# First attention sum: three tiles move to PSUM, and ScalarE's round is put in another order

**Profile.** How to read it: one execution, slowest core, us unless ns; L and a number is a source line. 1 busy time by engine, 2 the same in 40 slices (tenths; PEclk the granted TensorE clock), 3 DMA queues, 4 the chain that set the end, 5 groups by cost and what they waited for, 6 DMA issues and landing times. The chain is left out here.

```text
span 4747.9 us, 82711 instructions
## 1 busy us (share of the span) xinstructions
PE 3500.8 (74%) x18822; PEld 2815.3 (59%) x18822; DVE 2650.5 (56%) x8500; ACT 1355.3 (29%) x4722; POOL 3336.3 (70%) x3373
## 2 busy tenths in 40 slices
PE   4999999999488888888758988889977433334333
PEld 2555555555477777777748877778863333333333
DVE  6677667665356566666665666666555333333332
ACT  4444444443344444444432222222222000000000
POOL 4777777776577777777527777777741777777776
PEclk8999999999555555555565555555558555555555
DMA  4555454441343333433312223332225222222222
GB/s 94 111 105 99 88 88 88 88 91 28 106 99 100 100 101 100 97 100 98 68 39 60 74 72 77 81 86 60 55 72 195 53 51 51 51 51 52 51 51 57
DMA packets 489982, 378.46 MB, mean 80 GB/s; under 512 B 307216, under 2 KB 442170, under 8 KB 486443
## 3 DMA queue, kind: packets, MB, share of 16 engines
q0 software_dynamic: 106496, 184.24, 17.5%
q1 hardware_dynamic: 383272, 192.14, 16.9%
HBM read 327.50 MB, written 33.83 MB: 76 GB/s over the span
## 5 line engine op out<-in xcount | busy, mean ns | idle before, releaser
L1193 POOL DMA_INDIRECT gat_row<-tab,gat_index x832 | 850.0, 1022 | 296.3 <-issue 222.0
L1193 POOL DMA_INDIRECT mlp_row<-tab,mlp_index x832 | 841.6, 1012 | 308.1 <-issue 241.0
L1193 POOL DMA_INDIRECT rel_row<-tab,rel_index x832 | 817.5, 983 | 283.7 <-issue 236.9
L1193 POOL DMA_INDIRECT att_row<-tab,att_index x832 | 802.3, 964 | 265.1 <-issue 250.0
L1564 PE MATMUL rel_ps_sum<-rel_row,rel_hot 128*128 128x128 f32 x1664 | 426.0, 438 | 658.5 <-DMA rel_row<-tab,rel_index 636.3
L1564 PEld LDWEIGHTS rel_ps_sum<-rel_row,rel_hot 128*128 128x128 f32 x1664 | 370.5, 328 | 714.6 <-DVE rel_hot L1587 396.3
L1791 PE MATMUL gat_ps_sum<-gat_row,gat_hot 128*128 128x136 f32 x1664 | 441.6, 446 | 179.4 <-ACT gat_sums L1740 128.9
L1986 PE MATMUL att_ps_sum<-att_row,att_hot 128*128 128x136 f32 x1664 | 443.1, 446 | 121.2 <-DVE acc L1496 116.9
L1791 PEld LDWEIGHTS gat_ps_sum<-gat_row,gat_hot 128*128 128x128 f32 x1664 | 387.6, 330 | 194.4 <-ACT gat_hot L1734 123.1
L1496 DVE TENSOR_TENSOR acc<-acc,rel_ps_sum 128x128 f32 x416 | 119.6, 287 | 678.6 <-PE rel_ps_sum L1564 648.7
L1986 PEld LDWEIGHTS att_ps_sum<-att_row,att_hot 128*128 128x128 f32 x1664 | 379.2, 324 | 196.9 <-DVE acc L1496 192.4
(11 more groups left out here) (275 smaller groups left out, 6092.6 us busy)
## 6 DMA issues: line engine op xcount, KB each, us to landing
mlp_aim<-in_dst SPq DMA_DIRECT2D x416, 128.0 KB
gat_aim<-in_dst SPq DMA_DIRECT2D x416, 128.0 KB
mlp_row<-in_edge_attr SPq DMA_DIRECT2D x416, 64.0 KB
tab<-n_stage SPq DMA_DIRECT2D x25, 1024.0 KB
mlp_row<-tab,mlp_index POOLq DMA_INDIRECT x832
gat_row<-tab,gat_index POOLq DMA_INDIRECT x832
att_row<-tab,att_index POOLq DMA_INDIRECT x832
rel_row<-tab,rel_index POOLq DMA_INDIRECT x832
```

What stands on the lines that cost most here:

```text
L1193: gp.indirect_dma_start(rows[n][b][:, t, :], None, tables[n], bass.IndirectOffsetOnAxis(index[b][:, n, t:t + 1], axis=0)).then_inc(s_g[b], 16)
```

**Old kernel.**

- Median of 3 runs: 4735.3 us (4725.31 to 4736.79)
- Profiled execution, its own time: 4749.68 us
- Its span: 4747.9 us
- Share of the span busy: TensorE, VectorE, ScalarE, GpSimd: 74%, 56%, 29%, 70%
- Mean granted TensorE clock: 0.647 of full speed
- First attention, middle stretch 1500 to 2100 us: 438 of its 832 gathers, 109 of its 208 blocks
- ... TensorE clock there (stretches of 150 us): 0.51 to 0.52

**Reference program.**

```python
xp = (x @ W).reshape(N, H, F)
e = _elu(s_src[src] + s_tgt[tgt], ELU_ALPHA)
m = jax.ops.segment_max(e, tgt, num_segments=N)
ex = jnp.exp(e - m[tgt])
denom = jax.ops.segment_sum(ex, tgt, num_segments=N)
alpha = ex / denom[tgt]
msg = alpha[:, :, None] * xp[src]
out = jax.ops.segment_sum(msg, tgt, num_segments=N)
```

**Modification.** Four things, all in the first attention:

- The fades are still computed in SBUF (`faded`), and VectorE copies them into a PSUM bank before they are used. The faded accumulator row is written to PSUM (`kept`) rather than back to the accumulator, and the addition reads it there.
- TensorE writes the lanes in their final order, through a strided view of the PSUM bank. The scan reads the scores from PSUM; ScalarE copies the node numbers alone.
- TensorE's `lanes` waits for VectorE's second step over the lanes of the group before, and not for ScalarE's copy.
- ScalarE's round: `lay` keeps lag 0, all other stages have 4 more, and `keep_sum`, `measure_gap` and `make_hot` stand ahead of the stages that act once in 8 blocks.

```diff
-            def to_lanes(k, n, b, q):
                 act.wait_ge(s_lane, n + 1)
                 ge(act, s_top, n)
-                for bank, to in ((p_loc, lane_loc), (p_e, lane_e)):
-                    ins = act.copy(in_lane(to), bank[0:LANES, :].rearrange("l (h t p) -> l h t p", h=2, p=P))
-                ins.then_inc(s_laned, 1)
+                act.copy(lane_loc, p_loc[0:LANES, :]).then_inc(s_laned, 1)
...
-            pipeline(act, [(0, lay), (0, bring_tgt), (4, at_end(bring_local)), (5, at_end(fifth_exp)),
-                           (6, at_end(to_lanes)), (9, at_end(weight)), (14, measure_gap), (15, make_hot), (19, keep_sum), (21, at_end(fade_exp))], WIDE)
+            pipeline(act, [(0, lay), (4, bring_tgt), (23, keep_sum), (18, measure_gap), (19, make_hot),
+                           (8, at_end(bring_local)), (9, at_end(fifth_exp)), (10, at_end(to_lanes)), (13, at_end(weight)),
+                           (25, at_end(fade_exp))], WIDE)
...
             def lanes(k, n, b, q):
-                ge(pe, s_laned, n)
+                ge(pe, s_run, 3 * n - 1)
...
-                    pe.matmul(p_loc[0:LANES, t * P:(t + 1) * P], local[:, side(b), t].rearrange("p i h -> p (i h)"), g.ident[:],
+                    pe.matmul(in_lane(p_loc[0:LANES, :])[:, t // HALF_TILES, t % HALF_TILES, :], local[:, side(b), t].rearrange("p i h -> p (i h)"), g.ident[:],
...
-                v.tensor_tensor(joined[:, :, 1:HALF], node[:, :, 1:HALF], node[:, :, 0:HALF - 1],
+                v.tensor_tensor(joined[:, :, 1:HALF], far[:, :, 1:HALF], node[:, :, 0:HALF - 1],
...
-                v.tensor_tensor_scan(lane_run, same[:, 0:BLOCK], lane_e, 0.0, ALU.mult, ALU.max).then_inc(s_run, 1)
+                v.tensor_tensor_scan(lane_run, same[:, 0:BLOCK], p_e[0:LANES, :], 0.0, ALU.mult, ALU.max).then_inc(s_run, 1)
...
             def scale(k, n, b, q):
                 v.wait_ge(s_fade, n + 1)
+                v.tensor_copy(fade[:, side(b)], faded[:, side(b)]).then_inc(s_shown, 1)
+                v.wait_ge(s_shown, n + 1)
...
-                    v.tensor_tensor(split, split, fade[:, side(b), 0, i].unsqueeze(2).broadcast_to([P, H, f + 1]),
+                    v.tensor_tensor(kept.rearrange("p (h f) -> p h f", h=H), split,
+                                    fade[:, side(b), 0, i].unsqueeze(2).broadcast_to([P, H, f + 1]),
                                     ALU.mult).then_inc(s_mul, 1)
                     v.wait_ge(s_mul, n + 1)
-                    v.tensor_tensor(there, there, sums[:, side(b), i, 0:W].unsqueeze(1), ALU.add).then_inc(s_acc, 1)
+                    v.tensor_tensor(there, kept.unsqueeze(1), sums[:, side(b), i, 0:W].unsqueeze(1), ALU.add).then_inc(s_acc, 1)
```

More of the change, by code:

```diff
@@ L1615, in softmax_sum @@
         lane = g.TMP[0:LANES].rearrange("p a f -> p (a f)")
-        lane_loc, lane_e, lane_run, lane_top, lane_mark = (lane[:, n * BLOCK:(n + 1) * BLOCK] for n in range(5))
+        lane_loc, lane_run, lane_top, lane_mark = (lane[:, n * BLOCK:(n + 1) * BLOCK] for n in range(4))
         same = lane[:, 5 * BLOCK:6 * BLOCK + 1]
@@ L1619, in softmax_sum @@
         most = c.sb("most", [P, 2 * GROUP + 1, H])
-        fade = c.sb("fade", [P, 2, 2, 2 * GROUP, H])
+        faded = c.sb("fade", [P, 2, 2, 2 * GROUP, H])
         fifth = c.sb("fifth", [P, 1])
-        p_t, p_wgt = c.ps("t"), c.ps("wgt")
+        p_t, p_wgt, p_fade = c.ps("t"), c.ps("wgt"), c.ps("fade")
+        fade = p_fade[:, 0:2 * 2 * 2 * GROUP * H].rearrange("p (s o i h) -> p s o i h", s=2, o=2, h=H)
+        kept = p_fade[:, 512 - W:512]
         wgt = p_wgt[:, 0:TILES * LANES].rearrange("p (t i h) -> p t i h", t=TILES, h=H)
@@ L1627, in softmax_sum @@
         (s_ix, s_init, s_hot_t, s_tgt, s_t, s_low, s_fifth, s_e, s_loc, s_lane, s_laned, s_run, s_top, s_back, s_less,
-         s_wgt, s_msg, s_hot, s_sum, s_kept, s_most, s_arg, s_fade, s_part, s_scaled, s_mul, s_acc, s_gap) = (
+         s_wgt, s_msg, s_hot, s_sum, s_kept, s_most, s_arg, s_fade, s_part, s_scaled, s_mul, s_acc, s_gap, s_shown) = (
             c.sem(n) for n in ("ix init hot_t tgt t low fifth e loc lane laned run top back less wgt msg hot sum kept "
-                               "most arg fade part scaled mul acc gap").split())
+                               "most arg fade part scaled mul acc gap shown").split())
         block = c.block()
@@ L1743, in fade_exp @@
                 act.wait_ge(s_arg, n + 1)
-                act.activation(fade[:, side(b)], fade[:, side(b)], ACT.Exp).then_inc(s_fade, 1)
-            pipeline(act, [(0, lay), (0, bring_tgt), (4, at_end(bring_local)), (5, at_end(fifth_exp)),
-                           (6, at_end(to_lanes)), (9, at_end(weight)), (14, measure_gap), (15, make_hot), (19, keep_sum), (21, at_end(fade_exp))], WIDE)
+                act.activation(faded[:, side(b)], faded[:, side(b)], ACT.Exp).then_inc(s_fade, 1)
+            pipeline(act, [(0, lay), (4, bring_tgt), (23, keep_sum), (18, measure_gap), (19, make_hot),
+                           (8, at_end(bring_local)), (9, at_end(fifth_exp)), (10, at_end(to_lanes)), (13, at_end(weight)),
+                           (25, at_end(fade_exp))], WIDE)
         @block.tensor
@@ L1769, in lanes @@
                 for t in range(TILES):
-                    pe.matmul(p_loc[0:LANES, t * P:(t + 1) * P], local[:, side(b), t].rearrange("p i h -> p (i h)"), g.ident[:],
+                    pe.matmul(in_lane(p_loc[0:LANES, :])[:, t // HALF_TILES, t % HALF_TILES, :], local[:, side(b), t].rearrange("p i h -> p (i h)"), g.ident[:],
                               start=True, stop=True)
-                    mm = pe.matmul(p_e[0:LANES, t * P:(t + 1) * P], score[:, side(b), t].rearrange("p i h -> p (i h)"),
+                    mm = pe.matmul(in_lane(p_e[0:LANES, :])[:, t // HALF_TILES, t % HALF_TILES, :], score[:, side(b), t].rearrange("p i h -> p (i h)"),
                                    g.ident[:], start=True, stop=True)
@@ L1831, in tops @@
                 ge(v, s_back, n)
-                joined, node = (x.rearrange("l (h e) -> l h e", h=2) for x in (same[:, 0:BLOCK], lane_loc))
-                v.tensor_tensor(joined[:, :, 1:HALF], node[:, :, 1:HALF], node[:, :, 0:HALF - 1],
+                joined, node, far = (x.rearrange("l (h e) -> l h e", h=2) for x in (same[:, 0:BLOCK], lane_loc, p_loc[0:LANES, :]))
+                v.tensor_tensor(joined[:, :, 1:HALF], far[:, :, 1:HALF], node[:, :, 0:HALF - 1],
                                 ALU.is_equal).then_inc(s_run, 1)
                 v.wait_ge(s_run, 3 * n + 1)
-                v.tensor_tensor_scan(lane_run, same[:, 0:BLOCK], lane_e, 0.0, ALU.mult, ALU.max).then_inc(s_run, 1)
+                v.tensor_tensor_scan(lane_run, same[:, 0:BLOCK], p_e[0:LANES, :], 0.0, ALU.mult, ALU.max).then_inc(s_run, 1)
                 v.wait_ge(s_run, 3 * n + 2)
@@ L1865, in fades @@
                 v.wait_ge(s_most, 3 * n + 1)
-                old, new = fade[:, side(b), 0], fade[:, side(b), 1]
+                old, new = faded[:, side(b), 0], faded[:, side(b), 1]
                 v.tensor_tensor(old, most[:, 0:2 * GROUP, :], keep.unsqueeze(2).broadcast_to([P, 2 * GROUP, H]), ALU.mult)
```

**Predicted.** The prediction took GpSimd's gathers in the first attention as the pace-setter: 4735 less 44 us (shorter waits) less 11 us (shorter gathers) is 4680 us, with 4640 to 4722 in 8 of 10 cases.

**Effect.** The kernel now needs 1.3% less time.

| | before | after |
|---|---|---|
| Median | 4734.51 us (4725.31 to 4736.79, 4 runs) | 4669.11 us (4667.3 to 4671.67, 4 runs) |
| Ratio, 95% interval | | 0.9866 (0.9849 to 0.9883) |
| Profiled execution, its span | 4749.68, 4747.9 us | 4669.61, 4667.8 us |
| First attention, first to last gather's start | 1219.7 to 2354.1 us | 1218.1 to 2283.8 us |

The kernel is 65.4 us faster. The first attention went from 1134.4 us to 1065.7, 68.7 us less, so it holds the whole gain. (The profiled execution before took 15 us more than the median; the two profiled executions are 80.1 us apart, and the other 11 us lie outside this stage.)

A forecast was written before the change was run, and what follows sets the result against it.

The forecast's parts named there:

- The pace-setter: First attention: the gathers on GpSimd set the pace, busy 451.8 us of the 600 us stretch, 114.3 us lost to issue.
- The step on waits: GpSimd in the first attention: 34.9 us of waits, 66 us over the whole stage; two thirds go, 44 us.
- The step on the gathers: First attention's gathers, 1032 ns against 964 in the second: full difference 57 us over 832, a fifth taken, 11 us.
- PSUM costs VectorE no more per instruction: VectorE, first attention: 132 elements take 294 ns either way; the PSUM half adds a short copy per group.
- The step on the order of ScalarE: ScalarE's round: copy ahead of a group's stages frees the bank earlier; most of TensorE's 67.3 us of stumbles go.
- that on the lead: ScalarE's index for GpSimd: laid four steps earlier, the 12.5 us of waits for it in 600 us go too.
- The way to a slower end: Scores-to-weights chain sets the pace: some 2.3 us more per group, 26 times, about 4795 us; slower at all 0.06.

**Why the prediction was right in its sum and wrong in its terms.**

The forecast was 4680 us (4640 to 4722), 55 us faster; it came out at 4669.11, 65.4 us faster. The pace-setter was named rightly: the gathers on GpSimd. But the forecast was a sum of two terms, 44 us for shorter waits of GpSimd and 11 us for shorter gathers. Set against GpSimd's busy and idle time, both were mis-sized, in opposite directions, and that their errors nearly cancelled was luck.

**The main cause is two limits lifted at once.** One was the long gathers; the other was the old order of ScalarE's stages, under which blocks and indices came to GpSimd at a pace of their own. With the long product's operand moved to PSUM and nothing else, the gathers lost 50.1 us of busy time, gained 48.5 us of idle time, and the kernel took 4735.04 us against 4730.59: busy and idle time of the stage's gathers stayed at 1145 us. With the new order alone, GpSimd's waits beyond the step between gathers fell from 32.1 to 1.5 us, the long gathers set the pace, and the kernel took 4700.88 us. Only both together let the 50 us count: 4669.11. The gains of the halves alone, 10.3 us for all the moves to PSUM and 29.7 us for the round, make 40.0 us; both together gave 65.4, so 25.4 us belong to neither half by itself. The forecast added its terms as if each could be had without the other, and that is the step of it that did not hold.

**The step on waits was too large: 44 us forecast, 17.9 measured.** It took the 34.9 us that GpSimd's row put down to TensorE and to the index, in 600 us, as time that could go, and two thirds of it over the stage as gain. Most of those intervals were 0.30 us long, which is the step between any two gathers and stays. Counting after the first gather only gaps over 0.33 us, less 0.30 us each, the whole stage had 32.1 us of real waits before, and 13.2 us after. Had the count of times been read beside the total (46 for 22.4 us, most of them at the 0.30 us step), the term would have been half as large. The 17.9 us are not what the round was worth, though: with shorter gathers and the old order there are 65.7 us of real waits, and the round takes most of these away too. Its worth was 29.7 us alone and 55.1 us on top of the moves to PSUM.

**The step on the gathers was too small: 11 us forecast, 49.8 measured.** It set the 1032 ns of a gather in the stretch of 600 us against 964 in the second attention, and took a fifth of the difference, since the cause wasn't shown. The cause was to be seen in the timeline: a gather of 2.77 us under a product of 2.35 us, in 23 of the 26 groups of 8 blocks, where the median gather takes 0.95. With that one operand back in SBUF in the changed kernel, gathers of up to 3.10 us came back, 38.2 us beyond the usual in all. The 416 pairs of short instructions on the accumulator, of 0.3 us each, matter little: with them still in SBUF and only the long product's operand moved, the gathers were already down to 799.9 us. The forecast that PSUM costs VectorE no more per instruction held (297 ns for the multiplication after, 294 before), though the rows it was read from show SBUF operands alone. As time, the shorter gathers were worth nothing under the old order and 35.7 us, with all moves to PSUM, under the new one.

**The step on the order of ScalarE held, that on the lead did not.** The forecast was that TensorE stands behind ScalarE's gap, one-hot and copy after each group's weights, and that the copy ahead of the group's stages frees it. With the change, TensorE's wait for the copy went from 67.3 us in 600 to none. With the old order put back in the changed kernel, the wait for the copy was 70.9 us in 600 again and the kernel took 4724.11 us; with the new order and no lead, it took 4671.67, no slower than the full change by more than the runs' spread. So laying the index earlier gave nothing that shows, and the 12.5 us that the row put down to the index in 600 us were no gain to be had: they are 14.1 us after, with the lead, and 10.8 without.

**The way to a slower end did not come about.** The forecast gave 4795 us for the case that the chain from scores to weights sets the pace, since the stages of a group stand behind copy, gap and one-hot now, 2.3 us of work. But at the group that was looked at ScalarE waits 7.34 us for the weights anyway, after that work, and the stage is 68.7 us shorter and not longer.

What stays open: what closes the loop of the old round, at 1125 to 1146 us of gathers and waits in the four kernels with it. Copy, gap and one-hot were moved together, so which of the three had to move is not shown. TensorE's own work also became shorter with the new order: over the stage its sums and its products for the target's score took 763.1 us after and 798.2 before, at a granted clock of 0.54 in the 600 us stretch against 0.52, both mostly the lower of its two levels (1.2 GHz). How much of the order's worth lies in that, and how much in the wait for the copy, the runs do not separate. The moves to PSUM as a whole beat the product's operand alone by 14.9 us of stage. One of their parts is that ScalarE no longer copies the scores: one copy of 588 ns less in ScalarE per group would be 15.3 us over 26 groups; that it is this copy was not tried.

**What to carry to other kernels.**

When an engine paces a stage, look at the longest of its instructions beside the median, and at what ran under them: here 23 gathers out of 832 carried 37.4 of the 49.8 us that the gathers lost. Before pricing a wait, take off the step that the engine needs between any two instructions. And where two limits lie within a few per cent of each other, price them as the larger of two, not as a sum: here one of them, lifted alone, gave nothing.

In an engine that serves both every block and every group, try the work that frees a buffer for others ahead of the work that waits for a chain: here the new round gave 29.7 us alone and 55.1 us on top of the moves to PSUM, and as much when the index was laid no earlier.

**What the runs showed of the hardware.**

Here an indirect gather that started while VectorE ran the long product with both inputs in SBUF finished only 0.81 to 0.83 us after the product's end; in the kernel before and in the changed kernel with the product's fade back in SBUF this held for each of the 23 gathers that started under it. With ScalarE's new round alone it held for 22 of 23, and one ended 1.03 us after. The gathers held under a lane scan that reads two SBUF tiles ended 0.75 to 0.77 us after the scan. The same product with one input in PSUM takes as long (2354 ns on average, 2347 before) and in the changed kernel holds none of the 42 gathers that start under it. So the price of the second SBUF operand is not in VectorE's own row at all.

The Trainium skill, "SBUF — State Buffer", section "Who interferes with whom", says that a VectorE instruction with two SBUF inputs contends with a GpSimd instruction that reads SBUF, and that issue order decides which of the two blocks. The trace agrees for a product that starts first: the gather behind it took 2.77 us. The other direction no run here shows: the product took 2.34 to 2.35 us before, also where a gather was running when it started. The same section reports a probe in which `tensor_tensor` did not stall DMA. For the indirect gathers here, whose indices lie in SBUF, a `tensor_tensor` did hold the GpSimd instruction that issues them, and for these the measurement decides.
